# One register for two addresses, and sixteen steps' registers at a load, in the scatter stage of a graph attention kernel

### What does this kernel compute?

```python
def gat_conv(x, edge_index, edge_attr, W, a_src, a_dst, We, a_edge, b):
    xs = x @ W
    a = (xs @ a_src)[src] + (xs @ a_dst)[dst] + edge_attr @ We @ a_edge
    a = jnp.where(a > 0, a, 0.2 * a)
    m = jax.ops.segment_max(a, dst, num_segments=n)
    e = jnp.exp(a - m[dst])
    s = jax.ops.segment_sum(e, dst, num_segments=n)
    w = e / (s[dst] + 1e-16)
    out = jax.ops.segment_sum(w[:, None] * xs[src], dst, num_segments=n)
    return out + x + b
...
out = relu(where(type == 0, ov, where(type == 1, orr, oi)))
return layernorm(x + out)
```

### Which lines change?

The path has one coordinate sum: step s, block a and tile b satisfy a + b = s + const in a window of 32, so the y slot is worked out from the PSUM address of the same step and the constant s. For this the PSUM slots run in falling order. A load takes the addresses of 16 steps (HC) in place of 8 and the two counts of the sixteenth step; the wait for M stays at every eighth step. The y loads are announced in another order: load j - 1 is awaited and announced before the wait that precedes load j.

```diff
-            for c in range(CHUNKS):
-                s0 = c * CHUNK
+            for s0 in range(0, RUN, HC):
                 _, at = nc.values_load_multi_w_load_instructions(
-                    tabN[0:1, 0:2, s0:s0 + CHUNK], engines=[PE_ENGINE], min_val=0, max_val=3968,
+                    tabN[0:1, 0, s0:s0 + HC], engines=[PE_ENGINE], min_val=0, max_val=3968,
                     skip_runtime_bounds_check_because=because)
                 _, need = nc.values_load_multi_w_load_instructions(
-                    tabN[0:1, 2:4, s0 + CHUNK - 1:s0 + CHUNK], engines=[PE_ENGINE], min_val=0, max_val=3968,
+                    tabN[0:1, 1:3, s0 + HC - 1:s0 + HC], engines=[PE_ENGINE], min_val=0, max_val=3968,
                     skip_runtime_bounds_check_because=because)
...
-                pe.wait_ge(g_M, c + 1)
-                for u in range(CHUNK):
-                    mm(ps[:, bass.ds(at[u], P)], lhsT=M[:, (s0 + u) % MR, :], rhs=y_flat[:, bass.ds(at[CHUNK + u], P)],
+                for u in range(HC):
+                    s = s0 + u
+                    if u % CHUNK == 0:
+                        pe.wait_ge(g_M, s // CHUNK + 1)
+                    tile = ((at[u] + P * ((s - 31) % 32)) & (32 * P - 1)).with_bounds(min_val=0, max_val=31 * P)
+                    mm(ps[:, bass.ds(at[u], P)], lhsT=M[:, s % MR, :], rhs=y_flat[:, bass.ds(tile, P)],
                        start=False, stop=True, skip_group_check=True).then_inc(n_step, 1)
...
             for j in range(Y_CHUNKS):
                 if j >= 4:
+                    for k in range(0 if j == 4 else j - 1, j):
+                        announce(k)
                     first = YC * (j - 3)
                     passed = sp.value_load(srow_i[0:1, first:first + 1], min_val=first, max_val=STEPS)
                     sp.wait_ge(n_step, passed)
                 load_y(j)
-                if j >= 2:
-                    announce(j - 2)
-            for j in range(Y_CHUNKS - 2, Y_CHUNKS):
-                announce(j)
+            announce(Y_CHUNKS - 1)
...
-                copy(bank((4 + g) % 8), xz[:, c % XZ, 4 * (g % 4):4 * (g % 4) + 4, :].rearrange("p j c -> p (j c)"))\
+                copy(bank(7 - g % 8).rearrange("p (j c) -> p j c", c=C)[:, ::-1, :], xz[:, c % XZ, 4 * (g % 4):4 * (g % 4) + 4, :])\
...
-                stt(view, bank((4 + g) % 8).rearrange("p (j c) -> p j c", c=C), 0.0, view, ALU.max, ALU.add)\
+                stt(view, bank(7 - g % 8).rearrange("p (j c) -> p j c", c=C)[:, ::-1, :], 0.0, view, ALU.max, ALU.add)\
...
-                o.done(ts(tmpI[:, 0, :], a_idx[:, :], 16.0, None, ALU.add))
-                o.done(ts(tabI[:, 2, :], b_idx[:, :], 31, 7, ALU.bitwise_and, ALU.logical_shift_left))
+                o.done(ts(tmpI[:, 0, :], a_idx[:, :], -1.0, 799.0, ALU.mult, ALU.add))
```

More of the change, by code:

```diff
@@ L70, in gat_kernel @@
     TP = NB // TL
-    KINDS = 5
+    KINDS = 4
     XG = 27
@@ L184, in gat_kernel @@
         M = areaA[:, 0:MR * P].rearrange("p (k n) -> p k n", k=MR)
-        tabN = areaA[0:1, MR * P:MR * P + 4 * SB * P].bitcast(i32).rearrange("p (k s) -> p k s", k=4)
+        tabN = areaA[0:1, MR * P:MR * P + 3 * SB * P].bitcast(i32).rearrange("p (k s) -> p k s", k=3)
         areaB = sb("areaB", [P, XZ * 16 * P])
@@ L456, in _ @@
                 sp.dma_start(hot_rows[EP + t].rearrange("(i p) n -> p i n", p=P), first_s[t]).then_inc(s_firstrows, 16)
-            sp.dma_start(tabN, tabs[SB:KINDS * SB, :].rearrange("(a k i) s -> a k (i s)", a=1, k=4)).then_inc(s_tabn_in, 16)
+            sp.dma_start(tabN, tabs[SB:KINDS * SB, :].rearrange("(a k i) s -> a k (i s)", a=1, k=3)).then_inc(s_tabn_in, 16)
             sp.wait_ge(v_w, 1)
@@ L793, in _ @@
             because = "block and tile numbers of the walk, which lie in its range"
-            for c in range(CHUNKS):
-                s0 = c * CHUNK
+            for s0 in range(0, RUN, HC):
                 _, at = nc.values_load_multi_w_load_instructions(
-                    tabN[0:1, 0:2, s0:s0 + CHUNK], engines=[PE_ENGINE], min_val=0, max_val=3968,
+                    tabN[0:1, 0, s0:s0 + HC], engines=[PE_ENGINE], min_val=0, max_val=3968,
                     skip_runtime_bounds_check_because=because)
                 _, need = nc.values_load_multi_w_load_instructions(
-                    tabN[0:1, 2:4, s0 + CHUNK - 1:s0 + CHUNK], engines=[PE_ENGINE], min_val=0, max_val=3968,
+                    tabN[0:1, 1:3, s0 + HC - 1:s0 + HC], engines=[PE_ENGINE], min_val=0, max_val=3968,
                     skip_runtime_bounds_check_because=because)
-                with pe.register(f"blocks{c}") as least:
+                with pe.register(f"blocks{s0}") as least:
                     pe.reg_alu(least, need[0], 1, ALU.max)
                     pe.wait_ge(a_pre, pe.snap(least, min_val=1, max_val=NB // 4))
-                with pe.register(f"tiles{c}") as least:
+                with pe.register(f"tiles{s0}") as least:
                     pe.reg_alu(least, need[1], 1, ALU.max)
                     pe.wait_ge(s_y, pe.snap(least, min_val=1, max_val=Y_CHUNKS))
-                pe.wait_ge(g_M, c + 1)
-                for u in range(CHUNK):
-                    mm(ps[:, bass.ds(at[u], P)], lhsT=M[:, (s0 + u) % MR, :], rhs=y_flat[:, bass.ds(at[CHUNK + u], P)],
+                for u in range(HC):
[4 more added lines that the diff above has]
+                    mm(ps[:, bass.ds(at[u], P)], lhsT=M[:, s % MR, :], rhs=y_flat[:, bass.ds(tile, P)],
                        start=False, stop=True, skip_group_check=True).then_inc(n_step, 1)
@@ L1072, in index_first @@
                 o.done(ts(tabI[:, 0, :], a_idx[:, :], -4.0, 4.0 * (NB - 1), ALU.mult, ALU.add))
-                o.done(ts(tmpI[:, 0, :], a_idx[:, :], 16.0, None, ALU.add))
-                o.done(ts(tabI[:, 2, :], b_idx[:, :], 31, 7, ALU.bitwise_and, ALU.logical_shift_left))
-                o.done(ts(tabI[:, 3, :], a_idx[:, :], 2, None, ALU.arith_shift_right))
-                o.done(ts(tabI[:, 4, :], b_idx[:, :], 3, None, ALU.arith_shift_right))
+                o.done(ts(tmpI[:, 0, :], a_idx[:, :], -1.0, 799.0, ALU.mult, ALU.add))
+                o.done(ts(tabI[:, 2, :], a_idx[:, :], 2, None, ALU.arith_shift_right))
+                o.done(ts(tabI[:, 3, :], b_idx[:, :], 3, None, ALU.arith_shift_right))
                 o.wait()
                 o.done(ts(tabI[:, 1, :], tmpI[:, 0, :], 31, 7, ALU.bitwise_and, ALU.logical_shift_left))
+                o.done(ts(tabI[:, 2, :], tabI[:, 2, :], 1.0, None, ALU.add))
                 o.done(ts(tabI[:, 3, :], tabI[:, 3, :], 1.0, None, ALU.add))
-                o.done(ts(tabI[:, 4, :], tabI[:, 4, :], 1.0, None, ALU.add))
                 o.wait()
```

### What did one profiled run look like?

The page is one execution under the profiler, slowest core; times in us unless marked ns, Lnnn a source line. Parts: engine busy times, 40 slices in busy tenths (PEclk is TensorE's granted clock), DMA queues, the critical chain, the costliest instruction groups (busy, mean ns, idle before and its releaser), DMA issues.

```text
span 1535.6 us, 24155 instructions
## 1 busy us (share of the span) xinstructions
PE 1033.3 (67%) x6841; PEld 905.2 (59%) x6841; DVE 1105.2 (72%) x2426; ACT 650.4 (42%) x2165; POOL 831.6 (54%) x741
## 2 busy tenths in 40 slices
PE   2186866566656679999998915666676566566564
PEld 1063644344446679999998904566565565555563
DVE  5576466676765389999999650577667777788884
ACT  1154123333300012222221201557768687888786
POOL 5077777400188877777770017656455545455551
PEclk9999999999999999999999958988878879978886
DMA  5599999977777579999996654687878879788864
GB/s 142 151 241 278 329 295 292 281 219 224 249 238 261 199 257 340 340 340 340 332 341 248 189 183 143 217 253 234 261 240 260 261 241 277 232 278 263 241 203 115
DMA packets 317261, 385.00 MB, mean 251 GB/s; under 512 B 31999, under 2 KB 243422, under 8 KB 317039
## 3 DMA queue, kind: packets, MB, share of 16 engines
q1 hardware_dynamic: 142778, 165.14, 33.2%
q10 hardware_dynamic: 149322, 144.86, 31.1%
q0 software_dynamic: 25040, 73.47, 14.4%
HBM read 258.82 MB, written 124.57 MB: 250 GB/s over the span
## 4 chain that ended last, share of the span: by engine, by line
PE 42%; DVE 15%; issue 13%; ACT 11%; DMA 11%; POOL 4%; SPq 1%; ACTq 1%; DVEq 1%; POOLq 0%
PE ps L742 18%; PE ps L810 13%; DMA areaA<-local_rows 10%; ACT areaB L938 8%; PE ps L681 5%; PE ps L582 3%; POOL areaA L571 3%; DVE areaB L1199 3%; ACT ps L816 2%; DVE areaA L1177 2%; DVE stats L1364 1%; DVE areaB L1360 1%; ACT areaB L836 1%; DVE al_d L1202 1%; DVE nbias L1380 1%
## 5 line engine op out<-in xcount | busy, mean ns | idle before, releaser
L810 PE MATMUL ps<-areaC,areaA 128*128 x2368 | 370.5, 323 | 215.8 <-issue 126.8
L511 POOL DMA_INDIRECT areaB<-in_x_dram,src_idx x400 | 436.0, 1090 | 123.9 <-issue 123.5
L810 PEld LDWEIGHTS ps<-areaC,areaA 128*128 128x128 f32 x2368 | 345.0, 233 | 241.9 <-issue 241.2
L571 POOL TENSOR_TENSOR areaA<-areaD,wS 128x1024 f32<-128x1024 fp8e4 x148 | 280.4, 1897 | 262.5 <-PE ps L810 258.8
L938 ACT ACTIVATE areaB<-areaB,nbias,rstd 128x128 f32<-128x128 f32 x784 | 315.5, 479 | 42.5 <-DVE nbias L1380 41.9
L742 PE MATMUL ps<-WV,areaB 128*125 128x129 f32 x2400 | 302.0, 280 | 12.3 <-DVE areaB L1278 12.3
L742 PEld LDWEIGHTS ps<-WV,areaB 128*125 128x125 f32 x2400 | 278.8, 189 | 29.3 <-DVE areaB L1278 22.5
L681 PE MATMUL ps<-T,areaA 128*125 x1181 | 179.9, 261 | 131.5 <-DVE areaA L1177 111.7
L681 PEld LDWEIGHTS ps<-T,areaA 128*125 128x125 bf16 x1181 | 174.4, 180 | 150.3 <-issue 147.4
L1360 DVE SCALAR_TENSOR_TENSOR areaB<-ps,areaB 128x512 f32<-128x512 f32 x196 | 134.4, 686 | 155.4 <-PE ps L810 141.4
L836 ACT ACTIVATE areaB<-areaB 128x128 f32<-128x128 f32 x392 | 116.1, 297 | 266.3 <-DVE areaB L1199 266.1
(11 more groups left out here) (211 smaller groups left out, 726.3 us busy)
## 6 DMA issues: line engine op xcount, KB each, us to landing
areaB<-in_x_dram SPq DMA_DIRECT2D x97, 512.0 KB, 5.8
out_dram<-areaB ACTq DMA_DIRECT2D x48, 1024.0 KB, 6.2
areaA<-local_rows SPq DMA_DIRECT2D x37, 1000.0 KB, 8.2
areaC<-y_rows SPq DMA_DIRECT2D x50, 512.0 KB, 4.8
xs_rows<-areaB POOLq DMA_DIRECT2D x66, 384.0 KB, 6.4
areaB<-xs_rows SPq DMA_DIRECT2D x66, 384.0 KB, 6.7
y_rows<-areaB ACTq DMA_DIRECT2D x66, 384.0 KB, 7.3
hot_rows<-areaC SPq DMA_DIRECT2D x37, 512.0 KB, 5.9
```

The costliest lines, as they stand in the source:

```text
L511: pool.indirect_dma_start(out=into, out_offset=None, in_=table, in_offset=bass.IndirectOffsetOnAxis(ap=idx[:, j:j + 1], axis=0)).then_inc( ...
L571: pool.tensor_tensor(M[:, s % MR:s % MR + CHUNK, :], hotN[:, c % HR, at:at + CHUNK * P].rearrange("p (s n) -> p s n", n=P), wS[:, s:s + CH ...
L810: mm(ps[:, bass.ds(at[u], P)], lhsT=M[:, (s0 + u) % MR, :], rhs=y_flat[:, bass.ds(at[CHUNK + u], P)], start=False, stop=True, skip_group_c ...
```

### How fast was the old version?

| | before |
|---|---|
| median of 3 runs | 1539.55 us |
| the profiled execution's own time | 1537.67 us |
| its span | 1535.6 us |
| TensorE matmul busy | 1033.3 us (67%) |
| VectorE busy | 1105.2 us (72%) |
| ScalarE busy | 650.4 us (42%) |
| GpSimd busy | 831.6 us (54%) |
| granted TensorE clock, mean | 0.922 of full |
| first and last matmul of the second stage (L810) | 935.1 to 1520.6 us |
| idle time of TensorE before L810 | 215.8 us, of it 126.8 us put down to "issue" |

### What was expected?

The prediction took TensorE to set the pace early in the second stage, ScalarE and VectorE late. Gains of 40 us early and 10 us late, minus 12 us, made 38 us less: 1502 us, range 1465 to 1545 us.

### What happened to the run time?

The edit cost 2.0% of the run time.

The changed kernel takes 1570.24 us (median of 4 runs, 1568.08 to 1572.58) against 1539.78 us before; the ratio is 1.020, 95% interval 1.0165 to 1.0234. It is slower by 30.5 us. The forecast was 1502 us.

The account below looks back on a forecast made before the run.

Parts of the forecast that it names:

- I expect the new ones to hide in the queue: TensorE, second stage: one or two added register operations per step, 55 ns each, vanish behind 256 ns of matrix work.
- the way to the other side: TensorE's issue path: two 55 ns operations over 1184 steps, 130 us, eat the 89 us; near 1580 us, slower 0.16.
- It removes 74 of 148 gaps: 74 x 1.2 = 89 us: TensorE, second stage: loading registers per sixteen steps saves 74 gaps of at least 1.2 us, 89 us of its time.
- Late in the stage ScalarE and VectorE take over: Late second stage: ScalarE busy 43 and VectorE 42 of 50 us, so the gain there is perhaps 10 us.
- some 12 us back: Second stage: waits for the sixteenth step's presets and y tiles, and y loads no longer overlapping, cost some 12 us.
- The reversed PSUM slots: Second stage: PSUM slots in reversed order move the same bytes and cost nothing.

### Why was the prediction wrong?

**The cause.** The change put two register operations in front of every step on TensorE's queue. Each is recorded with 36 ns but holds the queue for 97 ns, so a step takes the queue 327 ns where its matmuls take 224 ns at full clock. With the second address loaded from the table again and everything else of the change kept, the kernel took 1512.8 us against 1570.2: the arithmetic costs 57 us more than the loaded registers that it replaces. With a third operation added it took 1666.9 us.

**The step that failed: "I expect the new ones to hide in the queue".** The forecast compared 55 ns, the record of the one operation already there, with 256 ns of matrix work per step, and put the added operations at nothing. A record is not the time that the queue gives to an instruction: one operation already took 134 ns per step there, matmul issue included. Two more at 97 ns each lift that over 224 ns. The forecast did name this as the way to the other side, at near 1580 us, but gave a slower outcome a chance of 0.16. That 1580 us lies near the measured time is luck: it set 130 us of operations against 89 us of gaps, where TensorE's busy time rose by 55 us and its idle time fell by 31. Operations do not cost the same in every step: 363 of the changed kernel's 1184 steps lay wholly at half clock (1.2 of 2.4 GHz), 427 ns apart, and behind those 327 ns of queue hide.

**The gain: "It removes 74 of 148 gaps: 74 x 1.2 = 89 us".** The number of gaps did halve, and load time on the queue fell from 345 to 174 us. TensorE's idle time fell from 215.8 to 184.6 us only. The 1.2 us, which the forecast called the least, is the median gap: at 28 of the 147 loads the matmuls ran on without one, 41 gaps are over 2 us, and the mean is 1.44 us. After the change all 73 loads leave a gap, of 0.85 us at least. In the kernel before, a load started about 1.1 us (median) before the matmuls ahead of it had ended, because the queue ran ahead of them; a 1.2 us gap was what stuck out of a load of about 1.7 us (both instructions), with 0.54 us from its end to the next matmul. Once the queue is the slower of the two, the load starts only about 0.46 us before they end, and the gap grows to 2 us. Over the stage 178 us of that head start are lost, against 171 us of loads saved. Halving the loads without the arithmetic was worth 1540.4 - 1512.8 = 28 us, with loads of 32 registers that take 2.25 us where 16 take 1.1 us.

**"Late in the stage ScalarE and VectorE take over"** did not hold of either kernel. From the end of the loads to the first matmul the queue took a nearly constant time (median 0.542 us before, 0.736 us after; all excess over the smallest is 7 us and 1 us in the whole stage), so ScalarE's presets, the y tiles and GpSimd's matrices M were nearly always there already, whatever engine the view of releasers names. A busy share of 43 in 50 was not the limit. ScalarE and the output stores held TensorE back only where the arithmetic was left out: there the same excess is 47 us.

**The costs allowed for the grain, "some 12 us back",** fell away: the changed order of the y loads, put alone into the kernel before, measured 0.9994 of its time (0.9972 to 1.0015), and the changed kernel hardly waited for its sixteenth step. The reversed PSUM slots cost nothing, as forecast: the preset takes 591 ns after and 590 before, VectorE's read 687 and 686 (means).

**What the forecast did not see: loads of one size differ by up to four times.** The sixteen-register load takes 1.1 us as a median and 4.1 us at most. In the kernel before, the 35 such loads that began within 3.5 us after the issue of an output store (1 MB) took 3.06 us as a median and all more than 1.5 us; the other 113 took 1.13 us, and only 4 of them more than 1.5 us. In the changed kernel it is 2.83 us (23 loads) against 1.10 us (51). What the loads take above the median, 70 us in all before and 35 us after, lies almost wholly beside the stores. That the stores cause it is not shown, since no run moved them.

Still open are the 6.6 us (on average) that the programs with arithmetic lose ahead of the second stage.

### What carries over to other kernels?

Where an engine runs short instructions with addresses from registers, add up what its queue spends on one step, from one start to the next, and set that against the engine's time for the step: as long as the queue is faster, loads hide behind work already queued, and once it is slower, the operations set the pace and the loads come out of hiding as well. Before trading loaded registers for register arithmetic, price both by spacing in the trace, not by recorded duration: here two operations cost 194 ns a step, and sixteen more registers in a load cost 1.1 us per sixteen steps, 70 ns a step. A gap between two runs of matmuls is here the uncovered part of a load and the 0.5 to 0.7 us behind it, not the load's length.

### What did the runs show of the hardware?

- A register operation (ALU_OP) on TensorE's queue is recorded with 36 ns and takes 97 ns (median) from its start to the next record.
- A register load took 532 ns for 2 registers, 592 ns for 8, 1107 to 1132 ns for 16 and 2246 ns for 32 (medians), and up to 5.3 us.
- Where the queue is faster than the matmuls, its lead grows with the steps between two loads: a load started 1.08 us (median) before the last matmul ahead of it had ended with eight steps between loads, and 1.82 us with sixteen; with the arithmetic in the queue and sixteen steps it was 0.46 us.
- A 128x128 fp32 step (two matmul records) took 223 to 224 ns at full clock and 427 ns at half clock (medians).
- Sixteen-register loads that began within 3.5 us after the issue of a 1 MB output store took 3.06 us (median of 35), the others 1.13 us (113); a cause is not shown.
